# Two chunks spread per slot, a third taken from the slot before, and one-hots built on ScalarE in two more stages of a graph network

## Chip, cores and metric

The kernel runs on one core of a Trainium2 chip. The metric is device microseconds of the whole launch, lower is better. Medians are over the runs shown; the profile is one further execution.

## What is computed

A node table x of 100000 rows by 64 goes through four layers, all over the same 50000 edges. Before each layer h is the row-wise layer norm of x followed by a ReLU.

```
h = relu(norm(x));  x = x + sage(sage(h))            # two layers: h@W_self + (segment_sum(h[src], dst)/deg)@W_neigh + b, relu
h = relu(norm(x));  x = x + segment_sum(h[dst], src) # the other direction
h = relu(norm(x));  x = x + relu(sum_r segment_sum((h[src]@W[r]) of edges of type r, dst) + h@W_loop.T)
h = relu(norm(x));  x = x + segment_sum(h[src]*edge_weight, dst)
```

The arithmetic is fp32.

## The kernel before

**Layout.** The nodes are cut into NB = 196 blocks of 512 (128 partitions by C = 4). The stage `place_edges` sorts the edges twice, by dst (sort 0) and by src (sort 1), into T = 392 chunks of 128 edges each, and writes the sorted tables by indirect DMAs of GpSimd (line 150). Five calls of `phase` follow, one after the other: A and B are the two SAGE layers, C the sum by src, D the layer with eight relations, E the weighted sum. A, B, D and E use sort 0, C sort 1.

**Slots.** A phase walks over slots. A slot belongs to one block and looks at a window of K = 3 consecutive chunks of the sorted edges. A block whose edges lie in up to three chunks takes one slot; one with more takes further slots. `slots` works out for every slot its block, its first chunk, whether it continues a block (`keep`) and the offset of its block (`base`). The loop runs in iterations of U = 4 slots.

**Work of a slot.** GpSimd gathers the source rows of every chunk into `far`, 392 gathers in a phase, without ever waiting for a slot; `landed` counts groups of eight. VectorE makes `spread`: the rows of the slot's three chunks times the one-hot of the node's place among C = 4 (`spreading`, line 870). `place` is the one-hot of the node's row among 128, for three chunks. In A, B and D VectorE makes it with one instruction (line 861). In C and E, the `chained` phases, VectorE makes three differences `rel` (`relate`, line 852), and ScalarE makes the one-hot as relu(1 - |iota + rel|): three Abs and one Relu (`placing`, lines 760 and 765). TensorE multiplies `place` by `spread` three times into `ps_sum` (`front`, line 702); each fp32 product is two MATMUL rows in the trace. VectorE adds the result to `agg` (line 934), and the rest of the phase follows: in A `clamp`, `invert`, `average`, `add_own` on VectorE, `turn` and `product` on TensorE (lines 715, 722, 724), `evacuate` and `activate` on ScalarE (806, 812), and `store`, which issues two DMAs of 128 KB from ScalarE's queue (line 636). C stores one block by line 639 on ScalarE's queue and, for each pair of slots, two normed ones by line 649. In D the stores and loads are issued by SP; ScalarE has `kinds_evacuate`, `evacuate` and `receive`.

**Order.** Every engine runs its own list of stages, each with a lead in slots (`steps`). An engine works strictly in that order, and the DMA issues of an engine stand in the same list. ScalarE's list in A is activate (lead 1), evacuate (lead 2), store (lead 0); TensorE's is product (1), turn (2), front (5); VectorE's ends with spreading (5).

## Time and profile before

| | us |
|---|---|
| median of 3 runs | 4785.03 |
| lowest and highest | 4775.88, 4788.97 |
| the profiled execution | 4764.45 |
| its span | 4762.6 |
| granted TensorE clock, mean | 0.894 of full |

| engine | busy us | share |
|---|---|---|
| TensorE | 3394.0 | 71% |
| VectorE | 3852.9 | 81% |
| ScalarE | 1457.5 | 31% |
| GpSimd | 3229.0 | 68% |

The five phases are long loops of a steady rhythm, so a stretch of each, and the time of one slot in it, tell more than the shares of the whole span. A DMA issue on an engine's queue is not counted as busy; it is shown in the timeline as a row of that engine's queue (ACTq for ScalarE).

### The profile page before, as it was taken

Reading aid. Unit: us, or ns where it says so; the run is one execution under the profiler, and the core shown is the slowest. Engines: PE = TensorE matmul, PEld = TensorE weight load, DVE = VectorE, ACT = ScalarE, POOL = GpSimd, SP = SyncE. Lnnn points to the kernel's source line nnn. Section 1 sums busy time; section 2 is a strip of 40 time slices with the busy share of each in tenths; the row PEclk is TensorE's granted clock in tenths of the full one; section 3 lists DMA queues with packets and bytes.
Section 4 is the critical chain, followed back from the end, with each engine's and each line's share of the span. In section 5 each row is a group of like instructions: output and inputs, shape, how many; then the busy total and the mean of one; then the engine's idle time right before and its main releaser. Section 6 shows DMA issues by size and latency. Waiting matters only on the chain. (4 is left out here: it accounts for less than half of the span.)

```text
span 4762.6 us, 95567 instructions
## 1 busy us (share of the span) xinstructions
PE 3394.0 (71%) x16161; PEld 2445.2 (51%) x16161; DVE 3852.9 (81%) x9615; ACT 1457.5 (31%) x3623; POOL 3229.0 (68%) x2754
## 2 busy tenths in 40 slices
PE   4888888822999995555536555555999999467777
PEld 3444444411666663333324444444888888355556
DVE  6888887832999997999969888886888888477777
ACT  0222222200222220000005555553333333055556
POOL 2777777777888845777738888402888885277772
PEclk9777777766999998999979998997999999899999
DMA  1222222201555544555534444432444444244443
GB/s 41 90 87 92 90 94 85 85 11 50 150 147 150 148 140 120 158 159 161 163 92 122 123 123 123 116 102 83 118 122 123 123 122 117 83 107 116 112 117 115
DMA packets 536420, 533.49 MB, mean 112 GB/s; under 512 B 107794, under 2 KB 485906, under 8 KB 536340
## 3 DMA queue, kind: packets, MB, share of 16 engines
q1 hardware_dynamic: 255284, 252.16, 17.9%
q10 hardware_dynamic: 193248, 214.52, 13.1%
q0 software_dynamic: 87808, 66.01, 7.6%
q14 instruction: 62, 0.51, 0.0%
q8 instruction: 18, 0.29, 0.0%
HBM read 288.61 MB, written 243.70 MB: 112 GB/s over the span
## 5 line engine op out<-in xcount | busy, mean ns | idle before, releaser
L676 POOL DMA_INDIRECT far<-X,edges x784 | 910.5, 1161 | 433.0 <-issue 231.0
L676 POOL DMA_INDIRECT far<-Y,edges x784 | 918.5, 1172 | 331.0 <-issue 223.7
L676 POOL DMA_INDIRECT far<-H,edges x392 | 599.9, 1530 | 367.2 <-POOLq L47 248.1
L702 PE MATMUL B_ps_sum<-B_spread,B_place 128*128 128x256 f32 x1278 | 337.3, 402 | 297.4 <-DVE B_place L861 179.9
L150 POOL DMA_INDIRECT placed_dst<-load,row x392 | 400.8, 1022 | 189.1 <-issue 119.2
L150 POOL DMA_INDIRECT placed_src<-load,row x392 | 397.6, 1014 | 119.5 <-issue 119.5
L349 DVE SCALAR_TENSOR_TENSOR junk<-iota,blk,acc 128x208 f32<-128x208 f32 x784 | 332.7, 425 | 158.6 <-PE acc L211 136.8
L702 PEld LDWEIGHTS B_ps_sum<-B_spread,B_place 128*128 128x128 f32 x1278 | 231.4, 194 | 403.3 <-DVE B_place L861 236.7
L702 PE MATMUL A_ps_sum<-A_spread,A_place 128*128 128x260 f32 x1278 | 332.2, 396 | 142.6 <-DVE A_spread L870 135.0
L700 PE MATMUL C_ps_sum<-C_xb,ident 128*128 128x256 f32 x418 | 158.7, 465 | 369.1 <-issue 201.3
L702 PE MATMUL C_ps_sum<-C_spread,C_place 128*128 128x256 f32 x1254 | 346.7, 418 | 0.0
L702 PE MATMUL E_ps_sum<-E_spread,E_place 128*128 128x256 f32 x1278 | 332.5, 399 | 0.0
L702 PEld LDWEIGHTS A_ps_sum<-A_spread,A_place 128*128 128x128 f32 x1278 | 226.5, 190 | 193.5 <-issue 153.7
L702 PE MATMUL D_ps_sum<-D_spread,D_place 128*128 128x256 f32 x1278 | 312.5, 381 | 0.0
L700 PEld LDWEIGHTS C_ps_sum<-C_xb,ident 128*128 128x128 f32 x418 | 70.2, 210 | 458.0 <-issue 457.7
L191 PE MATMUL rows<-w_sage,turned 128*128 128x256 f32 x784 | 303.9, 524 | 0.0
L209 PE MATMUL acc<-block_hot,not_before 128*128 128x208 bf16 x782 | 230.9, 310 | 95.0 <-DVE junk L349 86.4
L700 PE MATMUL E_ps_sum<-E_xb,ident 128*128 128x256 f32 x426 | 148.5, 432 | 204.3 <-DVE E_spread L870 154.2
L702 PEld LDWEIGHTS C_ps_sum<-C_spread,C_place 128*128 128x128 f32 x1254 | 265.1, 211 | 44.2
L702 PEld LDWEIGHTS E_ps_sum<-E_spread,E_place 128*128 128x128 f32 x1278 | 257.8, 202 | 39.8
L812 ACT ACTIVATE A_made<-A_ps_mix 128x512 f32<-128x512 f32 x209 | 124.8, 597 | 463.9 <-PE A_ps_mix L724 463.9
L760 ACT ACTIVATE E_apart<-iota,E_rel 128x128 f32<-128x128 f32 x645 | 211.8, 391 | 150.1 <-issue 110.9
(250 smaller groups left out, 8251.7 us busy)
## 6 DMA issues: line engine op xcount, KB each, us to landing
D_hb<-H SPq DMA_DIRECT2D x216, 128.0 KB, 2.0
E_xb<-X SPq DMA_DIRECT2D x216, 128.0 KB
A_hb<-S SPq DMA_DIRECT2D x213, 128.0 KB, 2.2
B_hb<-S SPq DMA_DIRECT2D x213, 128.0 KB, 2.1
D_xb<-X SPq DMA_DIRECT2D x213, 128.0 KB
B_xb<-in_x SPq DMA_DIRECT2D x212, 128.0 KB
C_xb<-X SPq DMA_DIRECT2D x212, 128.0 KB
out_x<-E_agg ACTq DMA_DIRECT2D x210, 128.0 KB
```

What stands on the lines that cost most here:

```text
L150: nc.gpsimd.indirect_dma_start(out=io["tab"][a], out_offset=bass.IndirectOffsetOnAxis(ap=row[:, a, t:t + 1], axis=0), in_=load[a][:, t, :] ...
L191: mm = nc.tensor.matmul(out[:, k * 256:(k + 1) * 256], turned0[:, 2 * q + k, :], keepers["sage0"][:, :, :, :].rearrange("p c s d -> p (c s ...
L209: nc.tensor.matmul(acc[a][:, 0:NBP], not_before[:, :], hot[a][:, (c - 1) % G, :], start=False, stop=True, skip_group_check=True)
L349: v.scalar_tensor_tensor(out=junk[a][:, :], in0=iota[:, :], scalar=blk[a][:, bass.ds(t, 1)], in1=acc[a][:, 0:NBP], op0=ALU.is_equal, op1=A ...
L676: nc.gpsimd.indirect_dma_start(out=far[:, c, 0:D], out_offset=None, in_=io[rows_of][0:NB * BLK, :], in_offset=bass.IndirectOffsetOnAxis(ap ...
L700: nc.tensor.matmul(p[:, 0:W], ident[:, :], xb[:, u, :], start=True, stop=False)
L702: mm = nc.tensor.matmul(p[:, 0:sums], place[:, u % held, k, :], spread[:, u % 2, k, :, :].rearrange("p c d -> p (c d)"), start=(k == 0 and ...
L760: d = nc.scalar.activation(apart[:, u % 2, k, :], iota[:, 0:128], ACT.Abs, bias=rel[:, u, k:k + 1])
L812: nc.scalar.activation(made[:, u, :, :].rearrange("p s (c d) -> p c s d", d=D), ps_mix[u % 2][:, :].rearrange("p (c s d) -> p c s d", s=2, ...
```

## The change

A slot now spreads only the two chunks that it newly reaches. Its third chunk is the last one of the slot before, whose `spread` is still held, so `front` reads product k = 0 from `spread` of the slot before. `spread` and `place` get four buffers each. Which chunks a slot covers, and whether the chunk before it has edges of its block, is worked out anew in `slots`; where it has none, the first difference gets FAR added. The differences edges + base are written into `base` itself, once per sort: `relate` runs in A (for sort 0) and in C (for sort 1), and B, D and E read what A left. In A and D the one-hot `place` is now made by ScalarE, as in C and E; B keeps it on VectorE, as one comparison of two tensors. The memory of `kind_i` in D is shared with `by_kind`, and the column numbers of `edges` and `far` move by one or two.

```diff
-NCH = T + K
+NCH = T + 1
...
-SMAX = NB + -(-5 * T // 6)
+SMAX = NB + NPAIR + 2
...
+BY_ACT = ("A", "C", "D", "E",)
...
+                v.tensor_copy(chunk0[:, :], e_i[:, 0:NB])
+                link(v.tensor_copy(chunk1[:, :], e_i[:, 1:NB + 1]))
+                link(v.tensor_tensor(nslot[:, :], chunk1[:, :], chunk0[:, :], ALU.subtract))
+                link(v.tensor_scalar(s_i[:, :], nslot[:, :], 1.0, None, ALU.add))
+                link(v.tensor_scalar(s_i[:, :], s_i[:, :], 1, None, ALU.logical_shift_right))
+                link(v.tensor_scalar(nslot[:, :], s_i[:, :], 1.0, None, ALU.max))
+                link(v.scalar_tensor_tensor(out=floor_[:, :], in0=nslot[:, :], scalar=-2.0, in1=chunk1[:, :], op0=ALU.mult, op1=ALU.add))
+                link(v.tensor_scalar(floor_[:, :], floor_[:, :], 2.0, None, ALU.add))
+                link(v.tensor_tensor(joined[:, :], floor_[:, :], chunk0[:, :], ALU.subtract))
+                v.tensor_copy(chunk0[:, :], floor_[:, :])
+                v.tensor_scalar(joined[:, :], joined[:, :], 2.0, None, ALU.is_ge)
+                link(v.tensor_scalar(s_i[:, :], floor_[:, :], 1.0, None, ALU.add))
+                link(v.tensor_scalar(s_i[:, :], s_i[:, :], 1, None, ALU.logical_shift_right))
+                link(v.tensor_copy(floor_[:, :], s_i[:, :]))
...
+                link(v.scalar_tensor_tensor(out=came, in0=at, scalar=2.0, in1=came, op0=ALU.mult, op1=ALU.add))
+                link(v.tensor_tensor(came, came, went, ALU.min))
+                v.tensor_scalar(cols[:, 2, :], came, -1.0, 0.0, ALU.add, ALU.max)
+                link(v.tensor_tensor(both, both, cols[:, 4, :], ALU.mult))
+                link(v.scalar_tensor_tensor(out=both, in0=both, scalar=2.0, in1=cols[:, 4, :], op0=ALU.mult, op1=ALU.add))
+                v.tensor_scalar(cols[:, 3, :], both, -1.0, 3.0, ALU.mult, ALU.add)
...
-                    for f, out in enumerate((ids[a][:, 0, :], ids[a][:, 1, :], ids[a][:, 2, :]) if half == 0 else (keep[a][:, :], ids[a][:, 3, :], base[a][:, :])):
+                    for f, out in enumerate((ids[a][:, 0, :], ids[a][:, 1, :], ids[a][:, 2, :]) if half == 0 else (keep[a][:, :], ids[a][:, 3, :], base[a][:, :, 1])):
                         v.tensor_copy(out, rows[f][0:out.shape[0], 0:SROOM]).then_inc(rows_out, 1)
+                dve.wait_ge(rows_out, 6 * a + 6)
+                v.tensor_copy(base[a][:, :, 2], base[a][:, :, 1])
+                link(v.tensor_scalar(alone[:, :], keep[a][:, :], 2.0, None, ALU.is_ge))
+                v.scalar_tensor_tensor(out=base[a][:, :, 0], in0=alone[:, :], scalar=FAR, in1=base[a][:, :, 1], op0=ALU.mult, op1=ALU.add)
+                link(v.scalar_tensor_tensor(out=keep[a][:, :], in0=alone[:, :], scalar=-2.0, in1=keep[a][:, :], op0=ALU.mult, op1=ALU.add))
...
-        by_act = chained
+        relates = tag in ("A", "C")
+        by_act = tag in BY_ACT
         if by_act:
-            rel, apart = sb(q("rel"), [128, U, K]), sb(q("apart"), [128, 2, K, 128])
+            apart = sb(q("apart"), [128, 2, K, 128])
         else:
             behind = sb(q("behind"), [128, 128])
-        held = U if chained else 2
-        place = sb(q("place"), [128, held, K, 128])
-        spread = sb(q("spread"), [128, 2, K, C, wide_d])
+        place = sb(q("place"), [128, U, K, 128])
+        spread = sb(q("spread"), [128, U, K - 1, C, wide_d])
...
-                    mm = nc.tensor.matmul(p[:, 0:sums], place[:, u % held, k, :], spread[:, u % 2, k, :, :].rearrange("p c d -> p (c d)"),
+                    rows = spread[:, (u - 1) % U, 1, :, :] if k == 0 else spread[:, u, k - 1, :, :]
+                    mm = nc.tensor.matmul(p[:, 0:sums], place[:, u, k, :], rows.rearrange("p c d -> p (c d)"),
...
             def placing(n, u, r):
-                until(act, related[u], r + 1)
+                if relates:
+                    until(act, related[u], r + 1)
                 for k in range(K):
-                    d = nc.scalar.activation(apart[:, u % 2, k, :], iota[:, 0:128], ACT.Abs, bias=rel[:, u, k:k + 1])
+                    d = nc.scalar.activation(apart[:, u % 2, k, :], iota[:, 0:128], ACT.Abs, bias=base[:, bass.ds(n, 1), k:k + 1].rearrange("p a k -> p (a k)"))
                 d.then_inc(distance, 1)
                 until(act, summed[u], r)
...
             if relational:
-                steps(act, [(kinds_evacuate, 13, "pair"), (evacuate, 6), (receive, 12, "pair")])
+                steps(act, [(kinds_evacuate, 13, "pair"), (evacuate, 6), (receive, 12, "pair"), *([(placing, 7)] if by_act else [])])
             elif norm:
                 steps(act, [(root, 1), (squares, 2), (placing, 7), *of_edges, (store(act), 2), (store_normed(act), 0)])
             elif bias:
-                steps(act, [(activate, 1), (evacuate, 2), (store(act), 0)])
+                steps(act, [(activate, 1), (evacuate, 2), *([(placing, 7)] if by_act else []), (store(act), 0)])
             elif sage:
-                steps(act, [(store(act), 0)])
+                steps(act, [*([(placing, 7)] if by_act else []), (store(act), 0)])
...
             def relate(n, u, r):
                 if isinstance(n, int) and n < U:
                     load_chunk(n, u)
                 c0 = chunk_of(u)
-                until(dve, placed[u], r)
-                v.tensor_scalar(rel[:, u, :], edges[:, bass.ds(c0, K), 1:2].rearrange("p k w -> p (k w)"), base[:, bass.ds(n, 1)], None, ALU.add).then_inc(related[u], 1)
+                window = base[:, bass.ds(n, 1), :].rearrange("p a k -> p (a k)")
+                v.tensor_tensor(window, edges[:, bass.ds(c0, K), 1:2].rearrange("p k w -> p (k w)"), window, ALU.add).then_inc(related[u], 1)
             def spreading(n, u, r):
-                if isinstance(n, int) and n == 0 and not by_act:
+                if isinstance(n, int) and n == 0 and not relates:
                     load_chunk(n, u)
                 c0 = chunk_of(u)
-                w, c = before(u, r, 2)
+                w, c = before(u, r, 3)
                 until(dve, summed[w], c)
-                if not chained:
-                    v.scalar_tensor_tensor(out=place[:, u % 2, :, :], in0=edges[:, bass.ds(c0, K), 1:2].to_broadcast([128, K, 128]), scalar=base[:, bass.ds(n, 1)],
-                                           in1=behind[:, :].unsqueeze(1).to_broadcast([128, K, 128]), op0=ALU.add, op1=ALU.is_equal).then_inc(placed[u], 1)
+                if not by_act:
+                    if relates:
+                        until(dve, related[u], r + 1)
+                    v.tensor_tensor(place[:, u, :, :], base[:, bass.ds(n, 1), :].rearrange("p a k -> p (a k)").unsqueeze(2).to_broadcast([128, K, 128]),
+                                    behind[:, :].unsqueeze(1).to_broadcast([128, K, 128]), ALU.is_equal).then_inc(placed[u], 1)
                 if relational:
                     until(dve, received, n + U + 1)
                 elif u == 0:
                     until(dve, edge_scaled if edge_norm else landed, r + 2)
                     dve.sem_inc(taken, 1)
-                rows = far[:, bass.ds(c0, K), 0:wide_d].unsqueeze(2).to_broadcast([128, K, C, wide_d])
-                picks = hot[:, bass.ds(c0, K), :].unsqueeze(3).to_broadcast([128, K, C, wide_d])
-                v.tensor_tensor(spread[:, u % 2, :, :, :], rows, picks, ALU.mult).then_inc(spread_made[u], 1)
-                if by_act:
+                rows = far[:, bass.ds(c0, K - 1), 0:wide_d].unsqueeze(2).to_broadcast([128, K - 1, C, wide_d])
+                picks = hot[:, bass.ds(c0, K - 1), :].unsqueeze(3).to_broadcast([128, K - 1, C, wide_d])
+                v.tensor_tensor(spread[:, u, :, :, :], rows, picks, ALU.mult).then_inc(spread_made[u], 1)
+                if relates:
                     load_chunk(n + U, u)
...
+            v.memset(spread[:, U - 1, 1, :, :], 0.0).then_inc(primed, 1)
...
             if degrees:
-                steps(dve, [(add_up, 3), (clamp, 3), (add_own, 2), (invert, 3), (average, 3), (spreading, 5)])
+                steps(dve, [*([(relate, 8)] if relates else []), (add_up, 3), (clamp, 3), (add_own, 2), (invert, 3), (average, 3), (spreading, 5)])
             elif relational:
                 steps(dve, [(kinds, 14, "pair"), (add_up, 3), (choose, 10, "pair"), (mix, 1), (spreading, 5)])
             elif norm:
-                steps(dve, [(relate, 8), *early, (centre, 2), (variance, 1), (add_up, 3), *late, (total, 3), (reciprocal, 0), (last, 0), (spreading, 5)])
+                steps(dve, [*([(relate, 8)] if relates else []), *early, (centre, 2), (variance, 1), (add_up, 3), *late, (total, 3), (reciprocal, 0), (last, 0), (spreading, 5)])
             elif sage:
                 steps(dve, [(add_up, 3), (mix, 1), (average, 3), (add_own, 2), (spreading, 5)])
             else:
-                steps(dve, [(relate, 8), *early, (add_up, 3), *late, (spreading, 5)])
+                steps(dve, [*([(relate, 8)] if relates else []), *early, (add_up, 3), *late, (spreading, 5)])
...
-            "base": [sb(f"base{a}", [128, SROOM]) for a in range(2)],
+            "base": [sb(f"base{a}", [128, SROOM, K]) for a in range(2)],
```

## Rows read from the trace of the kernel before

**Rows 1.** Busy time in a steady stretch of A, then of C, then of D.

```profile
core 0: us, PE busy (x) PEld busy (x) DVE busy (x) ACT busy (x) POOL busy (x), PEclk, DMA share, GB/s
1300.00:1600.00 300.00, 297.60 (x1266) 204.87 (x1265) 290.31 (x682) 84.98 (x195) 240.88 (x195) 1.00 0.53 149
...
2550.00:3000.00 450.00, 262.63 (x936) 187.96 (x934) 399.37 (x789) 237.96 (x641) 360.71 (x293) 0.92 0.44 123
3400.00:3950.00 550.00, 517.07 (x3519) 463.68 (x3519) 469.19 (x1028) 191.60 (x588) 460.41 (x295) 1.00 0.43 122
```

**Rows 2.** By tile: first and last start of the placing matmuls of A and B.

```profile
L702 PE MATMUL A_ps_sum<-A_spread,A_place x1278: 382/383/772, 1159.2 to 1813.6; 128*128 128x260 f32 x183
...
L702 PE MATMUL B_ps_sum<-B_spread,B_place x1278: 379/379/791, 1841.8 to 2448.3; 128*128 128x256 f32 x183
```

**Rows 3.** Timeline of ScalarE in A, one slot: start, duration, queue or engine, instruction.

```profile
1500.92 0.60 ACT L812 ACTIVATE A_made<-A_ps_mix 128x512 f32<-128x512 f32 x1 [2.13 <-PE A_ps_mix L724]
1501.41 0.38 ACT L806 ACTIVATE A_turned<-A_ps_turn 128x256 f32<-128x256 f32 x1
1501.90 0.35 ACTq L636 DMA_DIRECT2D Y<-A_made  x1
1502.34 0.39 ACTq L636 DMA_DIRECT2D S<-A_made  x1
```

**Rows 4.** Timeline of TensorE in A, from one slot to the next.

```profile
1500.95 1.55 PE L702 MATMUL A_ps_sum<-A_spread,A_place 128*128 128x260 f32 x6
...
1503.95 0.46 PE L702 MATMUL A_ps_sum<-A_spread,A_place 128*128 128x260 f32 x1
```

**Rows 5.** Timeline of ScalarE in E.

```profile
4400.44 0.34 ACTq L639 DMA_DIRECT2D out_x<-E_agg  x1
4401.20 0.98 ACT L760 ACTIVATE E_apart<-iota,E_rel 128x128 f32<-128x128 f32 x3 [1.00 <-issue]
4402.21 0.52 ACT L765 ACTIVATE E_place<-E_apart 128x384 f32<-128x384 f32 x1
4402.98 0.34 ACTq L639 DMA_DIRECT2D out_x<-E_agg  x1
```

**Rows 6.** Timeline of ScalarE in C, two slots.

```profile
2801.06 0.30 ACT L776 ACTIVATE C_st<-C_st,eps 128x8 f32<-128x8 f32 x1 [3.12 <-issue]
...
2803.03 0.34 ACTq L639 DMA_DIRECT2D X<-C_agg  x1
2803.48 0.63 ACT L771 ACTIVATE C_sq<-C_xc 128x512 f32<-128x512 f32 x1 [0.68 <-issue]
2804.01 0.97 ACT L760 ACTIVATE C_apart<-iota,C_rel 128x128 f32<-128x128 f32 x3
...
2808.59 0.30 ACT L776 ACTIVATE C_st<-C_st,eps 128x8 f32<-128x8 f32 x1 [2.86 <-issue]
```

**Rows 7.** Groups of instructions by line, VectorE.

```profile
L870 DVE TENSOR_TENSOR B_spread<-far,B_hot 128x768 f32 x213 | 201.8, 947 | 28.8 <-POOLq L681 28.1 <-POOLq L683 0.5
...
L912 DVE TENSOR_TENSOR D_by_kind<-far,D_kind 128x512 f32 (+1 forms) x196 | 135.4, 691 | 127.2 <-PE D_ps_kind L735 108.5 <-POOLq L681 18.8
...
L861 DVE SCALAR_TENSOR_TENSOR B_place<-edges,base,B_behind 128x384 f32<-128x384 f32 x213 | 129.3, 607 | 1.2 <-issue 1.2
```

**Rows 8.** Groups by line, GpSimd: the gathers of B, then those of E.

```profile
L676 POOL DMA_INDIRECT far<-Y,edges x392 | 438.8, 1119 | 202.7 <-issue 114.0 <-POOLq L47 83.5 <-DMA far<-Y,edges 5.2
...
L676 POOL DMA_INDIRECT far<-X,edges x392 | 435.6, 1111 | 239.0 <-POOLq L47 119.8 <-issue 117.0 <-DMA far<-X,edges 2.1
```

**Rows 9.** Timeline of all engines in D: a gather and a spread.

```profile
3702.18 2.19 POOL L676 DMA_INDIRECT far<-H,edges  x1 [0.30 <-issue]
...
3702.61 0.95 DVE L870 TENSOR_TENSOR D_spread<-far,D_hot 128x768 f32 x1
```

**Rows 10.** By source line 787: the address steps of ScalarE ahead of its receives in D.

```profile
L787 ACTq FUSED_REGOPS  x352: 74/74/103, 3369.9 to 4026.2; - x176
```

**Rows 11.** By source line: the wait of VectorE ahead of phase A.

```profile
  PEq L47: 108.7, 1
```

More of the change, by code:

```diff
@@ L91, in place_edges @@
         row = sb("row", [128, 2, T], i32)
-        s_i, e_i, first_i = (sb(n, [128, NB + 1], i32) for n in ("s_i", "e_i", "first_i"))
-        first, nwin, stretched, nslot, shifted, floor_, slot0, slot1 = (
-            sb(n, [128, NB]) for n in ("first", "nwin", "stretched", "nslot", "shifted", "floor", "slot0", "slot1"))
+        s_i, e_i = sb("s_i", [128, NB], i32), sb("e_i", [128, NB + 1], i32)
+        chunk0, chunk1, joined, nslot, shifted, floor_, slot0, slot1 = (
+            sb(n, [128, NB]) for n in ("chunk0", "chunk1", "joined", "nslot", "shifted", "floor", "slot0", "slot1"))
+        alone = sb("alone", [128, SROOM])
         cols = sb("cols", [128, 6, J])
         aux = sb("aux", [128, 8, J])
-        aux_i = sb("aux_i", [128, 3, J], i32)
+        aux_i = sb("aux_i", [128, 1, J], i32)
         it_i = sb("it_i", [128, 1], i32)
@@ L433, in slots @@
                 for j in range(J):
-                    for k, table in ((1, slot0), (2, first), (3, nwin)):
+                    for k, table in ((1, slot0), (2, chunk0), (3, chunk1), (4, joined)):
                         link(v.scalar_tensor_tensor(out=junk[0][:, 0:NB], in0=iota[:, 0:NB], scalar=cols[:, 0, j:j + 1],
                                                     in1=table[:, :], op0=ALU.is_equal, op1=ALU.mult, accum_out=aux[:, k, j:j + 1]))
-                ends, at, chunk, wins, many, left, odd, real = (aux[:, k, :] for k in range(8))
+                ends, at, came, went, both, odd, left = (aux[:, k, :] for k in range(7))
@@ L438, in slots @@
                 link(v.tensor_tensor(at, pidx[:, :], at, ALU.subtract))
-                link(v.tensor_scalar(many, wins, 2.0, None, ALU.is_gt))
-                link(v.scalar_tensor_tensor(out=real, in0=many, scalar=1.0, in1=wins, op0=ALU.add, op1=ALU.mult))
-                link(v.tensor_tensor(real, at, real, ALU.is_ge))
-                link(v.tensor_copy(aux_i[:, 0, :], at))
-                v.tensor_scalar(aux_i[:, 1, :], aux_i[:, 0, :], 1, None, ALU.bitwise_and)
-                link(v.tensor_scalar(aux_i[:, 2, :], aux_i[:, 0, :], 1, None, ALU.logical_shift_right))
@@ L445, in slots @@
-                v.tensor_copy(odd, aux_i[:, 1, :])
-                link(v.tensor_copy(left, aux_i[:, 2, :]))
-                link(v.tensor_tensor(odd, odd, many, ALU.mult))
-                link(v.tensor_tensor(real, real, odd, ALU.max))
-                link(v.tensor_tensor(left, left, at, ALU.subtract))
-                link(v.tensor_tensor(left, left, many, ALU.mult))
-                link(v.tensor_tensor(left, left, at, ALU.add))
-                link(v.scalar_tensor_tensor(out=chunk, in0=left, scalar=float(K), in1=chunk, op0=ALU.mult, op1=ALU.add))
```

78 lines of the change are left out of this document (31 added, 47 removed).

## The prediction

> **What bounds the kernel now.** I read the page first: no engine is full over the span, so the kernel is a row of stages with different limits. Then a steady stretch of each phase [rows 1]: A has TensorE at 298 and VectorE at 290 of 300 us; C has VectorE at only 399 of 450; D has TensorE at 517 of 550. Then the pitch, the time from slot to slot. The placing matmuls are six to a slot, so 1278 are 213 slots, and first to last start gives 654.4/212 = 3.09 us in A and 606.5/212 = 2.86 in B [rows 2]. Last the timelines, to see what an engine that isn't "busy" does between its instructions.
>
> In A TensorE needs 3.00 us a slot when nothing holds it [rows 4]; VectorE holds it to 3.09. ScalarE has two short instructions and then two DMA issues, 0.35 and 0.39 us, which stand in its own queue and are not counted as busy [rows 3]. In C this matters most: from one C_st to the one two slots later are 7.53 us, 3.77 a slot, and the gaps between ScalarE's instructions are its own block-number loads and DMA issues: the first C_st says it came after 3.12 us of "issue", and C_sq starts 0.11 after the DMA issue ends (2803.37) [rows 6]. So ScalarE's queue, 53% "busy", sets C's pace. D is TensorE's, at 94%, with VectorE at 469 and ScalarE at 192 of 550 us [rows 1]. B is VectorE's, with the gathers close behind: 392 gathers at 1.12 us and 0.30 between them are 557 us of the phase's 606. E is the gathers': 1.11 + 0.30, 553 of 586 [rows 8]. The gathers run on GpSimd alone and wait for no slot.
>
> **The change part by part.**
>
> **Number of slots.** Counted by both rules from the seed's edges: sort 0 has 207 slots before and 208 after (12 blocks now need two), sort 1 has 201 and 203. In iterations of four both give 52 and 51, as before. TensorE still has three products a slot. So only what a slot costs can move.
>
> **A: the one-hot goes to ScalarE.** VectorE loses place (0.61 [rows 7] less its overlap with the next) and a third of spread, and gets a three-element relate: some 0.7 us off, to about 2.4 a slot. TensorE's 3.00 would then be next. But ScalarE's list becomes activate, evacuate, three Abs and a Relu, and the two DMA issues of the store behind them. I add starts, since these engines overlap instructions by 0.1: A_made to A_turned 0.49 [rows 3]; A_turned to the first Abs 0.28 (0.38 less the 0.10 by which an Abs starts before its forerunner's end: 2803.48 + 0.63 = 2804.11 against 2804.01) [rows 6]; first Abs to Relu 1.01 and Relu to DMA issue 0.77, since the block number is loaded only when the Relu has been handed over [rows 5]; first to second DMA issue 0.44 and the second 0.39 [rows 3]; then 0.11 to the next instruction [rows 6]; at the end of an iteration of four slots 0.42 in place of 0.11 (4400.78 to 4401.20) [rows 5], 0.08 a slot; and about 0.04 for the waits and counts ahead of A_made, an estimate. Sum 3.61 us. Every term is ScalarE's own, none waits for another engine. So the queue of ScalarE becomes the bound of A: (3.61 - 3.09) x 212 = **+110 us**. Low end: if the DMA issues run beside the Abs instructions, TensorE's 3.00 stays the pace, (3.00 - 3.09) x 212 = -19. High end: the bias of each Abs is now an address worked out from the slot's number; such a step takes ScalarE's queue 0.074 us where D has one already [rows 10]; if three of them, 0.22 a slot, are not hidden behind the instruction before, +45 more. I take them as hidden, because A_turned and each Abs run 0.3 or more meanwhile.
>
> **B: place stays, spread shrinks.** A two-tensor multiply of 768 elements is 947 ns, one of 512 is 691 (D_by_kind) [rows 7]: -0.26. The comparison now has two tensors and no per-partition scalar; bounds 0 and -0.06. VectorE would come to 2.54 a slot, -0.32 x 212 = -68 us. But the gathers are behind it, at 1.42 us each. A gather lasts 0.94 alone; in D one lasts 2.19, and it ends 0.81 after the spread ends (3702.61 + 0.95 = 3703.56; 3704.37) [rows 9]: it waited for VectorE's instruction. Shorter spreads let gathers through sooner. Floor: all at 0.94 + 0.30 is 486 us in place of 557, -71. Ceiling: none is let through sooner, 0. Two uncontended gathers need 2.48, as long as VectorE's new slot, so they will often just miss their gap; I take the middle, **-35 us**. The Trainium skill, "SBUF — State Buffer", section "SBUF: two separate sides", says that VectorE and GpSimd share one port pair under an exclusive lock, and that a VectorE instruction with two SBUF inputs holds it against a GpSimd operation that reads SBUF. The rows agree: 0.94 against 2.19.
>
> **C: ScalarE's list is unchanged.** VectorE gets 0.26 shorter a slot, but it waits for a queue that gets no shorter: **0 us**, bounds -8 (start and end of the phase) and +40 (three unhidden address steps, 0.2 x 204).
>
> **D: the one-hot goes to ScalarE here too**, but SP issues D's DMAs. ScalarE is busy 192 of 550 us [rows 1], 1.31 of 3.75 a slot; with 1.5 more it is 2.8, below TensorE's 3.75. The placing stands last in its list, behind evacuate and receive, so the next D_turned isn't behind it when the turn comes. If that cover failed, each 0.1 would cost 20 us. VectorE's relief helps nothing, it is at 85% and TensorE at 94%. **0 us**, bounds -10 and +20.
>
> **E: relate goes, spread shrinks.** The gathers bound it: 0.17 us over 0.94 each is 67 us in all, most of it waiting for spreads of 0.95. Taken by the squares of the lengths, four spreads and two 0.68 steps of the edge norm in four slots, 3.6 to 0.9, the spreads have 53 of it. The waiting of one who comes at random goes with the square of the length: (0.69/0.95)^2 = 0.53, so 25 of the 53 go: **-25 us**, bounds 0 and -67.
>
> **Sorting stage and starts.** `slots` has about as many short VectorE steps; behind them VectorE sits idle for 108.7 us, until the scatters of GpSimd are through [rows 11]. That hides it. If that cover were gone, a few us. Five short memsets: +1.
>
> **Sum** against the profiled execution (4764.45, of which the span is 4762.6): 110 - 35 + 0 + 0 - 25 + 1 = +51, so 4815. The median shown is 20.6 above that execution; I add the change to it: 4785 + 51 = **4836 us**, 1.1% slower.
>
> **The rivals.**
>
> *TensorE stays the pace of A.* That holds if ScalarE's queue issues the stores while its Abs instructions run. The rows speak against it: in E the DMA issue begins 0.25 after the Relu ends, and the next Abs begins after the issue [rows 5]. Then A is -19 and the sum -19 - 35 - 25 + 1 = -78: 4707 us, faster. It decides at ScalarE's sum of 3.00. The Trainium skill, "DMA: Bandwidth & Descriptors", section "Issuing engines are not separate DMA queues", says that an engine's time to start a DMA is usually small next to the DMA itself; by that rule one would leave the issues out, and this rival would follow. Chance 0.10.
>
> *The gathers take their whole bound in B and E.* -71 and -67 with A at +110: -27, 4758 us. For it speaks that the floor is only 0.94; against it that B's VectorE stays near full. Chance 0.08.
>
> *The addresses aren't hidden.* A +45 and C +40 more: 4921 us. Chance 0.08.
>
> *The change doesn't do what it says*, for instance a slot count that grows into another iteration: four slots of 3 to 4 us in a phase, within the forecast's range. It has no chance of its own.
>
> **How the numbers follow.** Forecast 0.74, rivals as above. The range: A between +85 and +140, B and E together between -100 and -20, C and D up to +20, gives 4768 to 4895; it holds most of the forecast's case and leaves out most of the first and third rival. About 0.3% (14 us) is what a measurement can tell. Faster by more than that 0.15 (first rival, half of the second and the forecast's low edge), within it 0.10, slower 0.75.
>
> **What the profile after would show.** Right: A's pitch near 3.6 with TensorE down to some 83% there and with ScalarE's idle time before A_made gone; C's pitch within 0.05 of before with VectorE less busy; D's pitch 3.75; B's below 2.75 with gathers under 1.35 us apart; E ending with its gathers. Wrong: ScalarE still waiting for A_ps_mix in A, or a pitch of A near 3.0; C following VectorE; D_turned late in D.

## The result, and the profile after

| | us, median | range | against before |
|---|---|---|---|
| before | 4784.8 | 4775.88 to 4788.97 | |
| changed | 4903.55 | 4899.43 to 4908.67 | 1.0249 [1.0236, 1.0262] |

The change made the kernel 118.75 us slower, 2.5%. The forecast was 4836 us and 1.1% slower: the direction is right, the time lies 8.6 us above the range's upper end.

The profiled execution took 4906.37 us, its span is 4904.6. The one of before had a span of 4762.6, so between the two traces there are 142.0 us to be placed. They are more than the 119 between the medians because the profiled execution of before lay 20.4 under this median, and that of the changed kernel 2.8 over its own. I measured every phase from the first to the last start of its placing matmuls (with the matmul of its own rows that opens a sum):

| stage | before | after | difference | forecast |
|---|---|---|---|---|
| A | 654.5 | 765.5 | +111.0 | +110 |
| B | 606.5 | 659.1 | **+52.6** | **-35** |
| C | 797.5 | 793.2 | -4.3 | 0 |
| D | 788.5 | 786.7 | -1.8 | 0 |
| E | 587.5 | 563.1 | -24.4 | -25 |
| sorting, and between phases | | | +8.9 | +1 |
| sum | | | +142.0 | +51 |

Nearly the whole miss is one line of this table, B. The phases can be read from the tile view of the changed kernel; the counts of placing matmuls are those of before, so no slot came or went [rows 2]:

```profile
L699 PE MATMUL A_ps_sum<-A_spread,A_place x1278: 382/383/773, 1164.5 to 1930.1; 128*128 128x260 f32 x183
L699 PE MATMUL B_ps_sum<-B_spread,B_place x1278: 379/379/792, 1961.0 to 2620.1; 128*128 128x256 f32 x183
L699 PE MATMUL C_ps_sum<-C_spread,C_place x1254: 379/379/634, 2660.8 to 3453.1; 128*128 128x256 f32 x180
L699 PE MATMUL D_ps_sum<-D_spread,D_place x1278: 379/379/634, 3500.2 to 4286.3; 128*128 128x256 f32 x183
```

The busy time of a steady stretch of A, B, C and D in the changed kernel, with the columns of [rows 1]:

```profile
core 0: us, PE busy (x) PEld busy (x) DVE busy (x) ACT busy (x) POOL busy (x), PEclk, DMA share, GB/s
1300.00:1600.00 300.00, 246.42 (x1078) 172.17 (x1076) 194.32 (x579) 186.07 (x494) 228.54 (x235) 1.00 0.48 134
2050.00:2450.00 400.00, 224.98 (x751) 153.24 (x752) 315.31 (x751) 0.00 (x0) 323.52 (x252) 0.88 0.50 144
2700.00:3150.00 450.00, 259.59 (x941) 185.69 (x942) 364.56 (x791) 240.56 (x646) 351.60 (x323) 0.92 0.44 126
3600.00:3950.00 350.00, 329.33 (x2244) 295.25 (x2243) 224.30 (x560) 252.53 (x750) 264.67 (x281) 1.00 0.49 132
```

In A TensorE and VectorE, both near 300 of 300 us before, are at 246 and 194, and ScalarE shows only 186: no engine is full, and still A is 111 us longer. The timeline of ScalarE in A, one slot and the start of the next, tells why:

```profile
1501.98 0.60 ACT L810 ACTIVATE A_made<-A_ps_mix 128x512 f32<-128x512 f32 x1 [1.20 <-issue]
1502.48 0.38 ACT L804 ACTIVATE A_turned<-A_ps_turn 128x256 f32<-128x256 f32 x1
1502.74 0.98 ACT L758 ACTIVATE A_apart<-iota,base 128x128 f32<-128x128 f32 x3
1503.75 0.52 ACT L763 ACTIVATE A_place<-A_apart 128x384 f32<-128x384 f32 x1
1504.52 0.34 ACTq L632 DMA_DIRECT2D Y<-A_made  x1
1504.95 0.39 ACTq L632 DMA_DIRECT2D S<-A_made  x1
1505.47 0.60 ACT L810 ACTIVATE A_made<-A_ps_mix 128x512 f32<-128x512 f32 x1 [1.20 <-issue]
```

In [rows 3] A_made had waited 2.13 us for a matmul of TensorE. Now the idle time before it is "issue" alone, its own queue. From A_made to A_made are 3.49 us. The four slots that begin at 1501.98 end at 1516.49, 3.63 a slot, where the sum had said 3.61.

The gathers of B, then of E, and B's two VectorE instructions, grouped by line in the changed kernel:

```profile
L672 POOL DMA_INDIRECT far<-Y,edges x392 | 499.4, 1274 | 412.2 <-POOLq L48 293.1 <-issue 117.0 <-DMA far<-Y,edges 2.1
L672 POOL DMA_INDIRECT far<-X,edges x392 | 408.2, 1041 | 463.8 <-POOLq L48 344.6 <-issue 114.6 <-DMA far<-X,edges 4.6
...
L870 DVE TENSOR_TENSOR B_spread<-far,B_hot 128x512 f32 x213 | 147.3, 692 | 120.7 <-POOLq L677 118.5 <-POOLq L679 2.0
L861 DVE TENSOR_TENSOR B_place<-base,B_behind 128x384 f32<-128x384 f32 x213 | 118.9, 558 | 1.1 <-issue 1.1
```

B_spread fell from 947 to 692 ns and B_place from 607 to 558 [rows 7], and that saved nothing: B's gathers rose from 1119 to 1274 ns each [rows 8], and B_spread now waits for them, 121 us in all where it waited 29. Steady gathers start 1.58 us apart (1.42 before), and 392 times 1.576 are 618 of the phase's 659 us. In E the same instruction, with the same shorter spread beside it, fell from 1111 to 1041.

The stretch of B was this before (columns as above), with a granted TensorE clock of 0.98 against 0.88 in the changed kernel:

```profile
1900.00:2300.00 400.00, 219.94 (x837) 150.33 (x835) 391.09 (x838) 0.00 (x0) 315.18 (x279) 0.98 0.56 160
```

The lower clock isn't what holds B. TensorE is busy 225 of 400 us there, and these are VectorE's waits in B of the changed kernel (us in total, times, longest); the 98.8 are waits for gathers, only the 12.0 for TensorE's sums:

```profile
DVE B_spread L870 <- POOLq L677: 98.8, 37, 5.2
DVE B_agg L934 <- issue: 13.3, 41, 0.4
DVE B_agg L934 <- PE B_ps_sum L699: 12.0, 28, 2.0
```

### The profile page after: what moved, and what is told of

Same layout as the page of the kernel before. It is cut to its first block and busy times, and to the rows that moved or that the text cites. A ratio compares the mean times of both kernels' runs of the same rounds, so it can differ in the third digit from the quotient of the medians.

```text
span 4904.6 us, 99134 instructions
## 1 busy us (share of the span) xinstructions
PE 3415.0 (70%) x16137; PEld 2470.3 (50%) x16137; DVE 3329.0 (68%) x9170; ACT 2057.6 (42%) x5343; POOL 2895.4 (59%) x2754
## 5 line engine op out<-in xcount | busy, mean ns | idle before, releaser
L672 POOL DMA_INDIRECT far<-X,edges x784 | 832.8, 1062 | 650.0 <-POOLq L48 411.7
L672 POOL DMA_INDIRECT far<-Y,edges x784 | 883.0, 1126 | 540.6 <-POOLq L48 302.3
L672 POOL DMA_INDIRECT far<-H,edges x392 | 374.4, 955 | 413.2 <-POOLq L48 294.0
L699 PE MATMUL B_ps_sum<-B_spread,B_place 128*128 128x256 f32 x1278 | 377.5, 439 | 312.6 <-issue 145.9
L699 PEld LDWEIGHTS B_ps_sum<-B_spread,B_place 128*128 128x128 f32 x1278 | 258.1, 216 | 432.0 <-issue 260.7
L699 PE MATMUL A_ps_sum<-A_spread,A_place 128*128 128x260 f32 x1278 | 317.3, 385 | 156.0 <-DVE A_spread L870 154.6
L793 ACT ACTIVATE C_edge_sq<-far 128x512 f32 (+1 forms) x49 | 30.1, 614 | 705.1 <-DVE far L885 705.1
L912 DVE TENSOR_TENSOR D_by_kind<-far,D_kind 128x512 f32 (+1 forms) x196 | 135.7, 693 | 273.5 <-PE D_ps_kind L732 253.1
L758 ACT ACTIVATE A_apart<-iota,base 128x128 f32<-128x128 f32 x645 | 210.5, 398 | 206.7 <-DVE base L850 206.7
```

The costliest lines, as they stand in the source:

```text
L672: nc.gpsimd.indirect_dma_start(out=far[:, c + 1, 0:D], out_offset=None, in_=io[rows_of][0:NB * BLK, :], in_offset=bass.IndirectOffsetOnAxi ...
L699: mm = nc.tensor.matmul(p[:, 0:sums], place[:, u, k, :], rows.rearrange("p c d -> p (c d)"), start=(k == 0 and not relational and not chai ...
L758: d = nc.scalar.activation(apart[:, u % 2, k, :], iota[:, 0:128], ACT.Abs, bias=base[:, bass.ds(n, 1), k:k + 1].rearrange("p a k -> p (a k)"))
L793: nc.scalar.activation(edge_sq[:, :, :], far[:, bass.ds(g * G + 1, G), 0:D], ACT.Square).then_inc(edge_squared, 1)
L912: v.tensor_tensor(by_kind[:, u % 2, :, :].rearrange("p k (r d) -> p k r d", d=D), far[:, bass.ds(m * 2 + 1, 2), 0:D].unsqueeze(2).to_broad ...
```

## The experiments

Times are medians, ratios are to the kernel before on the same chip. Its median was 4784.8 us beside the changed kernel and 4761 to 4777 beside the experiments, so a difference between an experiment's median and the changed kernel's 4903.55 is uncertain by some 20 us. The phases' own times carry the readings. The pitch is the mean time from one B_agg (A_agg and so on) to the next, over slots 5 to 150. `BY_ACT` lists the phases whose one-hot ScalarE makes. A line of `...` in a diff marks what is left out; declarations and waits at a phase's end are left out without one.

### A: which part of ScalarE's queue costs the 111 us

**The one-hot of A back on VectorE**, everything else as changed.

```diff
-BY_ACT = ("A", "C", "D", "E",)
+BY_ACT = ("C", "D", "E",)
```

> The changed kernel, with the one-hot of A made by VectorE again; relate stays in A. If ScalarE's queue sets A's pitch of 3.6 us, A goes back to TensorE's 3.0 (3.00 to 3.10) and the kernel takes 110 to 130 us less than the changed one, some 4780. If A's pitch comes from the products that read the spread of the slot before, or from the buffers, it stays at 3.6 and the time at 4900.

Measured: 4754.91 us, ratio 0.995 [0.993, 0.9969], 149 us under the changed kernel; A takes 618.3 us, 147 less, and B 653.2. In steady A:

```profile
core 0: us, PE busy (x) PEld busy (x) DVE busy (x) ACT busy (x) POOL busy (x), PEclk, DMA share, GB/s
1300.00:1600.00 300.00, 300.00 (x1341) 214.22 (x1340) 281.16 (x825) 89.81 (x206) 233.37 (x219) 1.00 0.56 159
```

So the one-hot on ScalarE is the whole loss of A, and more. TensorE is now the pace, and its slot is 2.91 us, not the 3.00 that I had read from [rows 4]; there are 1341 matmuls in 300 us where there were 1266 [rows 1]. So a busy share of 298 of 300 us didn't mean that TensorE was at its own pace. That it waited for VectorE (290 of 300 us) is the likely reading, but no wait of it is in the profile.

**A's two stores issued by SP**, the one-hot left on ScalarE.

```diff
-                       *([(store(sp), 0)] if relational else [])])
+                       *([(store(sp), 0)] if relational or bias else [])])
...
-                steps(act, [(activate, 1), (evacuate, 2), *([(placing, 7)] if by_act else []), (store(act), 0)])
+                steps(act, [(activate, 1), (evacuate, 2), *([(placing, 7)] if by_act else [])])
```

> The changed kernel, with the two DMA issues of A's store on SP's queue in place of ScalarE's; the one-hot stays on ScalarE. If DMA issues count in ScalarE's queue as my sum had it, ScalarE needs 0.49 + 0.28 + 1.01 + 0.53 and the wait steps, some 2.4 us, TensorE's 3.0 becomes the pitch, and the kernel takes about 120 us less. If the issues run beside the Abs instructions and something else makes the 3.6, nothing changes.

Measured: 4781.5 us, ratio 1.0007 [0.9996, 1.0019]; A takes 642.1 us with a pitch of 3.02, 123 less than in the changed kernel. ScalarE in A of this kernel, one slot and the next A_made:

```profile
1503.27 0.60 ACT L810 ACTIVATE A_made<-A_ps_mix 128x512 f32<-128x512 f32 x1 [0.72 <-PE A_ps_mix L721]
1503.76 0.38 ACT L804 ACTIVATE A_turned<-A_ps_turn 128x256 f32<-128x256 f32 x1
1504.02 0.98 ACT L758 ACTIVATE A_apart<-iota,base 128x128 f32<-128x128 f32 x3
1505.03 0.52 ACT L763 ACTIVATE A_place<-A_apart 128x384 f32<-128x384 f32 x1
1506.18 0.60 ACT L810 ACTIVATE A_made<-A_ps_mix 128x512 f32<-128x512 f32 x1 [0.62 <-PE A_ps_mix L721]
```

The same four instructions, at the same distances, but the one released by TensorE again. Two DMA issues, neither of them "busy" time, were the difference between an engine with room and the bound of the phase. What keeps this pitch 0.11 above the 2.91 of the run before, no run shows. This also settles the first rival: the issues don't run beside the Abs instructions.

### B: what holds the gathers longer

A gather that VectorE doesn't hold lasts 0.94 us. A held one is longer, and ends 0.82 us after the end of one of VectorE's instructions, which tells where it got in. The point between two VectorE instructions that follow each other without a pause is called a seam here. A held gather is let in at one seam, and has been passed over at those that came after it asked and before that one.

**The one-hot of B on ScalarE too**, so that VectorE has no B_place.

```diff
-BY_ACT = ("A", "C", "D", "E",)
+BY_ACT = ("A", "B", "C", "D", "E",)
```

> The changed kernel, with B's one-hot on ScalarE as well. Theory of the gathers: B is held by gathers that wait for VectorE's instructions with two SBUF inputs, now 1.58 us apart; without place VectorE has gaps, the gathers come to 1.28 to 1.35 apart, B's pitch to 2.5 to 2.7, and the kernel takes 90 to 130 us less. If B is slowed by the products that read the spread of the slot before, B's pitch stays near 3.1.

Measured: 4815.51 us, ratio 1.0074 [1.0052, 1.0096]; B takes 570.5 us at a pitch of 2.74, with gathers 1.37 us apart. B is 89 us shorter than in the changed kernel, though VectorE, which it takes work from, was busy only 315 of 400 us there. The granted clock in B is 0.91 here (2000 to 2200), hardly above the changed kernel's 0.88, so the clock doesn't make the 3.18. The gathers and the pitch end just outside what was expected (1.28 to 1.35, 2.5 to 2.7).

**B without its gathers.** It leaves out B's 392 gathers.

```diff
-            for g in range(NG):
+            for g in range(0 if tag == "B" else NG):
...
-            pool.wait_ge(gathered[(NG - 1) % U], ((NG - 1) // U + 1) * 16 * G)
+            if tag != "B":
+                pool.wait_ge(gathered[(NG - 1) % U], ((NG - 1) // U + 1) * 16 * G)
```

> The changed kernel without the 392 gathers of B (its sums are then of A's rows). If the gathers hold B, B's pitch falls from 3.18 to VectorE's own 2.47 and the kernel takes 140 to 160 us less. If B is held by something in the slot itself, by the products that need the slot before or by TensorE's clock, the pitch stays above 3.0.

Measured: 4747.6 us, ratio 0.9972 [0.9956, 0.9987]; B takes 524.4 us, 135 less, at a pitch of 2.47. VectorE is busy 350.00 of 350 us there, so 2.47 is its own slot (the prediction had 2.54). What lies between 2.47 and the changed kernel's 3.18 is the gathers. Neither the products that need the slot before nor TensorE hold B.

**A pad in B's VectorE slot**: a one-input reduction of 208 elements, 0.36 us long, some 0.28 in a chain, behind each B_spread.

```diff
+        if tag == "B":
+            pad, padded = sb(q("pad"), [128, U]), sem(q("padded"))
...
+                if tag == "B":
+                    until(dve, padded, n)
+                    v.tensor_reduce(pad[:, u:u + 1], iota[:, 0:NBP], AX.X, ALU.add).then_inc(padded, 1)
```

> The changed kernel, with one more VectorE instruction in every slot of B, a reduction of 208 elements with one input, about 0.28 us, right after the spread; it computes nothing that is used. Theory of the gathers: the slot of VectorE grows from 2.47 to 2.75, two gathers fit into it again with one release after the spread and one before place, the gathers come to 1.38 to 1.42 apart and B's pitch falls from 3.1 to about 2.8: the kernel takes 50 to 70 us less though it does more work. Rival (VectorE's own work or the order of stages makes the 3.1): B's pitch grows by 0 to 0.28 and the time by up to 60 us.

Measured: 4946.97 us, ratio 1.0351 [1.0328, 1.0374]; B takes 705.7 us, 47 more instead of 50 to 70 less. This is where my first theory fell. It was the one that the prediction named in passing: two free gathers (2.48 us) just miss a slot of 2.5, so a slot of 2.8 should let both in. The gathers of this kernel were 1.68 us apart. The rival of the expectation, VectorE's own work or the order of the stages, had forecast such a time (up to 60 us more), but the run without gathers rules it out. So a longer slot doesn't let both gathers in. In front of B_place 20 held gathers were let in over slots 5 to 150, and 90 passed.

**A pad of 8 elements in its place** (the diff is against the kernel just above), some 0.07 us, to see whether it is the exact moment at which a gather comes to the seam.

```diff
-                    v.tensor_reduce(pad[:, u:u + 1], iota[:, 0:NBP], AX.X, ALU.add).then_inc(padded, 1)
+                    v.tensor_reduce(pad[:, u:u + 1], iota[:, 0:8], AX.X, ALU.add).then_inc(padded, 1)
```

> The changed kernel with place as the change has it and a reduction of only 8 elements after each spread of B, which shifts everything behind it by 0.06 to 0.1 us. Theory of the moment: in the changed kernel a gather let in at the end of a spread comes back 1.13 us later, 0.27 before the end of whole_sum, and is passed over; 0.07 later is a free moment, the gathers come to 1.3 to 1.4 apart, B's pitch to 2.6 to 2.8, 80 to 100 us less. Theory of the form: pitch 3.2 or more, no gain.

Measured: 4918.94 us, ratio 1.0315 [1.0283, 1.0347]; B 669.8 us, pitch 3.24, gathers 1.60 apart. It moves nothing for the better, so a shift of 0.07 us isn't it either; in front of B_place 20 were let in and 84 passed.

What the timelines say, then. This is the kernel before, VectorE and GpSimd in B, start and duration:

```profile
2200.64 0.41 DVE L959 TENSOR_TENSOR B_whole_sum<-B_mean,B_hb 128x256 f32<-128x256 f32 x1
2200.97 0.60 DVE L861 SCALAR_TENSOR_TENSOR B_place<-edges,base,B_behind 128x384 f32<-128x384 f32 x1
...
2200.77 1.10 POOL L676 DMA_INDIRECT far<-Y,edges  x1 [0.30 <-issue]
```

And this the changed one:

```profile
2307.60 0.42 DVE L959 TENSOR_TENSOR B_whole_sum<-B_mean,B_hb 128x256 f32<-128x256 f32 x1
2307.75 2.16 POOL L672 DMA_INDIRECT far<-Y,edges  x1 [0.30 <-issue]
2307.94 0.56 DVE L861 TENSOR_TENSOR B_place<-base,B_behind 128x384 f32<-128x384 f32 x1
2308.41 0.69 DVE L870 TENSOR_TENSOR B_spread<-far,B_hot 128x512 f32 x1
2309.01 0.48 DVE L934 SCALAR_TENSOR_TENSOR B_agg<-B_agg,keep,B_ps_sum 128x256 f32<-128x256 f32 x1
```

Both gathers start some 0.14 us into B_whole_sum. Before, the gather ends at 2201.87, which is 0.82 after that instruction's end (2200.64 + 0.41 = 2201.05): it got in at the seam in front of B_place. In the changed kernel it ends at 2309.91, and B_whole_sum ended at 2308.02, B_place at 2308.50, B_spread at 2309.10. The last is 0.81 earlier. It was passed over at two seams. Worked out in the same way for the gathers that were held, over steady B:

| kernel | in front of B_place: let in / passed | B_place's form | gathers apart | pitch |
|---|---|---|---|---|
| before | 151 / 8 | per-partition scalar | 1.42 | 2.88 |
| changed | 14 / 91 | two tensors, no scalar | 1.58 | 3.18 |

In both kernels the seam in front of B_agg lets in every held gather that comes to it (140 before and 101 after, over slots 5 to 150, none passed). B_agg has a per-partition scalar too, `keep`, and one of its inputs, `ps_sum`, is in PSUM.

So the third theory: what changed is the form of B_place. With a per-partition scalar as operand it opens the seam in front of it, as two bare tensors it doesn't.

**B_place in the old form**, with a scalar operand that is zero; all data and the result are as in the changed kernel.

```diff
-            behind = sb(q("behind"), [128, 128])
+            behind, zero = sb(q("behind"), [128, 128]), sb(q("zero"), [128, 1])
...
-                    v.tensor_tensor(place[:, u, :, :], base[:, bass.ds(n, 1), :].rearrange("p a k -> p (a k)").unsqueeze(2).to_broadcast([128, K, 128]),
-                                    behind[:, :].unsqueeze(1).to_broadcast([128, K, 128]), ALU.is_equal).then_inc(placed[u], 1)
+                    v.scalar_tensor_tensor(out=place[:, u, :, :], in0=base[:, bass.ds(n, 1), :].rearrange("p a k -> p (a k)").unsqueeze(2).to_broadcast([128, K, 128]), scalar=zero[:, 0:1],
+                                           in1=behind[:, :].unsqueeze(1).to_broadcast([128, K, 128]), op0=ALU.add, op1=ALU.is_equal).then_inc(placed[u], 1)
```

> The changed kernel with B's place in the form of before: one instruction of 384 elements with a per-partition scalar (here a zero), 0.61 us in place of 0.55. It tells what in B's change costs the gathers their openings. If it is the new form of place, which gathers pass over in front of and behind it, their interval goes back to 1.42 and B's pitch to 2.8, 50 to 60 us less. If it is the length of the slot (2.53 with this form, two gathers need 2.48), the gathers stay near 1.58 and the time within 20 us of the changed kernel.

Measured: 4803.92 us, ratio 1.0081 [1.0064, 1.0098], 100 us under the changed kernel; B takes 558.9 us, 100 less than changed and 48 less than before. Groups by line in B, and the timeline:

```profile
L672 POOL DMA_INDIRECT far<-Y,edges x392 | 397.5, 1014 | 412.0 <-POOLq L48 292.9 <-issue 118.2 <-DMA far<-Y,edges 0.9
...
L870 DVE TENSOR_TENSOR B_spread<-far,B_hot 128x512 f32 x213 | 145.2, 682 | 22.7 <-POOLq L677 21.6 <-POOLq L679 1.0
L861 DVE SCALAR_TENSOR_TENSOR B_place<-base,B_zero,B_behind 128x384 f32<-128x384 f32 x213 | 129.4, 608 | 1.1 <-issue 1.1
```

```profile
2202.93 0.41 DVE L959 TENSOR_TENSOR B_whole_sum<-B_mean,B_hb 128x256 f32<-128x256 f32 x1
2203.18 0.98 POOL L672 DMA_INDIRECT far<-Y,edges  x1 [0.30 <-issue]
2203.26 0.61 DVE L861 SCALAR_TENSOR_TENSOR B_place<-base,B_zero,B_behind 128x384 f32<-128x384 f32 x1
```

One instruction became 50 ns longer, and the phase 100 us shorter, twice what was expected. The gathers fell to 1014 ns, and the wait of B_spread for them from 121 to 23 us. The gather of the timeline ends at 2204.16, 0.82 behind B_whole_sum's end (2203.34). In front of B_place 128 held gathers were let in and none was passed.

**The same opcode with a constant 0.0 in place of the operand**, to part the opcode from its scalar (the diff is against the kernel just above).

```diff
-                    v.scalar_tensor_tensor(out=place[:, u, :, :], in0=base[:, bass.ds(n, 1), :].rearrange("p a k -> p (a k)").unsqueeze(2).to_broadcast([128, K, 128]), scalar=zero[:, 0:1],
+                    v.scalar_tensor_tensor(out=place[:, u, :, :], in0=base[:, bass.ds(n, 1), :].rearrange("p a k -> p (a k)").unsqueeze(2).to_broadcast([128, K, 128]), scalar=0.0,
```

> As b_place_stt, with the constant 0.0 in place of the per-partition zero. If the scalar operand opens the seam in front of place to the gathers, B is back at a pitch of 3.1 to 3.2 and the kernel at 4900; if the opcode does, B stays at 2.6 and the kernel at 4804.

Measured: 4904.7 us, ratio 1.0285 [1.0252, 1.0318]; B 655.3 us, pitch 3.16, gathers 1.57 apart, 14 let in and 81 passed in front of B_place: close to the changed kernel in every number. By line, in B:

```profile
L672 POOL DMA_INDIRECT far<-Y,edges x392 | 495.3, 1264 | 411.2 <-POOLq L48 292.0 <-issue 117.0 <-DMA far<-Y,edges 2.1
...
L861 DVE SCALAR_TENSOR_TENSOR B_place<-base,B_behind 128x384 f32<-128x384 f32 x213 | 116.8, 549 | 1.1 <-issue 1.1
```

The opcode is that of before, and doesn't help. The operand that is read per partition is what opens the seam. It also makes B_place 59 ns longer, but a slot longer by about as much, that of the pad of 8 elements, leaves the seam shut.

**The old form and the pad together**, as a second test of the form against the length of the slot.

```diff
+                    v.scalar_tensor_tensor(out=place[:, u, :, :], in0=base[:, bass.ds(n, 1), :].rearrange("p a k -> p (a k)").unsqueeze(2).to_broadcast([128, K, 128]), scalar=zero[:, 0:1],
...
+                    v.tensor_reduce(pad[:, u:u + 1], iota[:, 0:NBP], AX.X, ALU.add).then_inc(padded, 1)
```

> b_place_stt with the reduction of 208 elements of b_pad (0.28 us) in every slot of B. Theory of the form: place with a per-partition scalar stays open to the gathers, VectorE's slot of 2.81 sets the pitch, 2.81 to 2.85. Theory of the moment: with the reduction the gathers come to the seam in front of whole_sum at the same moment as in b_pad, are passed over there, and the pitch goes above 3.0.

Measured: 4865.28 us, ratio 1.0202 [1.0171, 1.0234]; B 619.9 us, pitch 2.90, gathers 1.46 apart. With the same pad the form takes 86 us off B (705.7 to 619.9), so it works at either length. The pitch lies between the two forecasts (2.81 to 2.85, and above 3.0), so the form isn't all. The pad itself costs 61 us (558.9 to 619.9), as much as 0.28 us on each of 213 slots. Here the seam in front of B_place isn't always open with the operand either: over slots 5 to 150 it let in 118 and passed 11. In front of B_whole_sum only 2 were let in. How many were passed there can't be told: most gathers come within hundredths of a us of that seam.

### D, and C

**The one-hot of D back on VectorE.**

```diff
-BY_ACT = ("A", "C", "D", "E",)
+BY_ACT = ("A", "C", "E",)
```

> The changed kernel with D's one-hot on VectorE again. My account has D held by TensorE at 3.75 with either: within 10 us of the changed kernel, D's pitch 3.75, while the gathers of D come later again (1.25 apart now). Rival: the move of D's one-hot bought or cost something in D that the phase's sum hides: a pitch off by more than 0.05.

Measured: 4902.16 us, ratio 1.0295 [1.0274, 1.0315], 1.4 us from the changed kernel's median. (The kernel before was 4761.22 beside this run, hence the higher ratio.) D takes 788.1 us against 786.7, though its gathers now start 1.28 us apart where they had 1.25. That step of the change neither costs nor gives, as the cover in the prediction said.

**A version that draws the consequences**: A's one-hot on VectorE, B's on ScalarE, and C's store of normed rows issued by SP.

```diff
-BY_ACT = ("A", "C", "D", "E",)
+BY_ACT = ("B", "C", "D", "E",)
...
-                       *([(store(sp), 0)] if relational else [])])
+                       *([(store(sp), 0)] if relational else []),
+                       *([(store_normed(sp), 0)] if norm else [])])
...
-                steps(act, [(root, 1), (squares, 2), (placing, 7), *of_edges, (store(act), 2), (store_normed(act), 0)])
+                steps(act, [(root, 1), (squares, 2), (placing, 7), *of_edges, (store(act), 2)])
```

> A version put together from what the runs showed: the changed kernel with A's one-hot on VectorE, B's on ScalarE, and in C the two normed stores of a pair of slots issued by SP in place of ScalarE. From the changed kernel 149 us less for A and 88 for B as measured. For C: if ScalarE's queue sets its pitch of 3.82, taking 1.1 us of issue a slot from it leaves VectorE's 3.1 to 3.5 (its 365 of 450 us busy), 60 to 130 us less; if C is held by VectorE and its latencies, C stays at 3.8. So about 4550 to 4610 by the first, 4670 by the second.

Measured: **4566.19 us, ratio 0.9585 [0.9569, 0.9601]**, 4.2% faster than the kernel before. A 618.3, B 568.2, C 692.9, D 788.2, E 565.3 us. C, in which nothing but the store moved against the changed kernel, is 100 us shorter. By tile, then ScalarE's waits from 2500 to 3000 (what waited for what: us in total, times, longest):

```profile
L702 PE MATMUL C_ps_sum<-C_spread,C_place x1254: 378/379/635, 2423.1 to 3115.1; 128*128 128x256 f32 x180
```

```profile
ACT C_st L777 <- DVE C_st L998: 152.8, 74, 3.1
ACT C_sq L772 <- DVE C_xc L992: 44.1, 73, 0.7
```

The changed kernel has these two instructions as well, in its waits from 2700 to 3150, but put down to "issue":

```profile
ACT C_st L774 <- issue: 173.7, 59, 3.1
ACT C_sq L769 <- issue: 33.9, 59, 0.7
```

There ScalarE's own queue kept them back, here they wait for VectorE. VectorE is now the fullest engine of C with 406 of 450 us (2550 to 3000), but not full; what makes up the rest of the new pitch of 3.41, no run shows.

**The same with the old form in A and B** in place of B's one-hot on ScalarE. C's store is moved as above.

```diff
-BY_ACT = ("A", "C", "D", "E",)
+BY_ACT = ("C", "D", "E",)
...
+                    v.scalar_tensor_tensor(out=place[:, u, :, :], in0=base[:, bass.ds(n, 1), :].rearrange("p a k -> p (a k)").unsqueeze(2).to_broadcast([128, K, 128]), scalar=zero[:, 0:1],
```

> The version put together before, but with B's one-hot on VectorE too and place in the form with a per-partition scalar in A and B. B was 559 us with that form and 568 with ScalarE; A's pitch is TensorE's 2.91 either way. From 4566: 0 to 15 us less. If the form costs A something, A's pitch rises above 2.95.

Measured: 4568.16 us, ratio 0.9579 [0.9553, 0.9604], the same time. B is 9.5 us shorter than in the version above (558.7), A 14 longer (632.2, pitch 2.98). A pitch above 2.95 was the sign for a form that costs A something: the operand that gives B its seam is no gain in A.

## Why the prediction was right or wrong

**A, right.** The sum of ScalarE's queue was 3.61 us a slot, and the pitch is 3.62 (3.63 over the four slots above); A grew by 111.0 for 110. Its terms hold one by one in the timeline after: A_made to A_turned 0.50 (0.49), A_turned to the Abs 0.26 (0.28), to the Relu 1.01 (1.01), to the first DMA issue 0.77 (0.77), to the second 0.43 (0.44), and to the next A_made 0.52 (0.50). The addresses of the Abs are hidden, as I took them; the third rival is out. The first rival is out too: it needed a queue of 3.00 us or less. The prediction set against this term what the Trainium skill says in "DMA: Bandwidth & Descriptors", section "Issuing engines are not separate DMA queues", that the time to start a DMA is usually small next to the DMA itself. The traces agree with the sentence as such: 0.34 to 0.41 us on ScalarE's queue, against 1.9 us from issue to landing for C's store H of the same size. What doesn't follow from it is that the start can be left out: here it stands in a queue that is the pace, and moving two of them away took 123 us off A.

**C and D, right.** C shortened by 4.3 us although VectorE lost 35 us of work in 450, because ScalarE's queue, not VectorE, sets its pace; the run with one DMA issue a slot moved away, which made C 100 us shorter, shows it. D stays with TensorE: 786.7 us with the one-hot on ScalarE, 788.1 without.

**E, right in size.** -24.4 for -25, with gathers of 1041 ns for 1111. No run here took E apart, so the split by squares of lengths remains an estimate that came out, perhaps by luck.

**B, the step that failed.** The prediction priced the new form of B_place by its duration alone, "The comparison now has two tensors and no per-partition scalar; bounds 0 and -0.06", and put the ceiling of the gathers at "none is let through sooner, 0". The duration was right: 607 to 558 ns. The ceiling was wrong: gathers can also be let through *later*. The same operand whose loss I had priced at up to 0.06 us a slot had given the gathers their opening in front of B_place (151 times in steady B). Without it a gather that comes there mostly waits through B_place (91 of 105), often through B_spread too, and B became 52.6 us longer. With the operand put back, and nothing else, B is 47.6 us shorter than before, the forecast's sign, a little more than its -35 and inside its bounds of 0 and -71. So the step on the spread had its direction and bounds right, though -35 was only their middle, and the effect of the form, 100 us, was not in the sum at all. In the trace of before there was a sign of it: B's gathers took 1.1 us beside an engine that was busy 391 of 400 us, so they had to get in at a seam, while those of D waited through the whole of D_spread for 2.19 us [rows 9]. I read the second and didn't ask at which seam the first got in.

Two gathers that need 2.48 us, and so "just miss their gap" in a slot of 2.54, was a wrong picture as well: a slot made longer by 0.28 us made B worse in both forms.

**The range.** Its parts don't add up to it: 140 for A, -20 for B and E, 20 for C and D and 1 on top of 4785 are 4926, not 4895. The measured time lies below that sum, but not for the forecast's reason: B and E together came to +28.2, outside their -100 to -20.

**The sorting stage and the starts, +8.9 for +1.** The last scatter of the sorting stage ends at 1131.9 us, 5.5 later than before; the rest are gaps between the phases. No run looked into it.

**TensorE's 3.00 in A** was 2.91. Nothing in the sum hung on it, but the first rival's price did, and so did the size of what the one-hot costs in A: 147 us against the kernel with it on VectorE.

**Open.** Why a seam in front of an instruction without a scalar operand is taken at times (14 of 105 here) and mostly not. The seam between B_place and B_spread, also in front of two bare tensors, let in 37 and passed 61 in the changed kernel. With the operand and the pad of 208 elements, gathers were passed over in front of B_place as well (11 of 129). The operand decides the large effect, but it is no full rule of which seam opens.

## What to carry to other kernels

Add up an engine's queue, not its busy time: a DMA issue with the load of its block number ahead of it was some 0.77 us behind a Relu here, and moving such issues to SP gave 123 us in A and 100 in C. Where GpSimd gathers beside a VectorE that is always busy, ask at which seam of VectorE's chain the gathers get in, and see to it that an edit there keeps that seam: the form of one instruction was worth 100 us here in B, its duration 10 (50 ns in each of 213 slots), and in A the same form cost 14. A bound of "no gain" is not the worst case of a shared resource; leave room for a loss.

## What the runs showed that I had not expected

- A gather held by VectorE ends 0.82 us after the instruction that held it, and one that isn't held lasts 0.94. That VectorE's instructions with two inputs in SBUF hold it agrees with the Trainium skill, "SBUF — State Buffer", "SBUF: two separate sides". Back-to-back instructions don't let it in at each seam: in front of B_place 128 of 128 held gathers got in with a per-partition scalar as third operand (118 of 129 where a pad stood behind B_spread), 14 of 105 without, and 14 of 95 with the same opcode and a constant.
- That operand costs 59 ns on 384 elements (608 against 549 ns) and took 96 us off B (655.3 to 558.9).
- A busy share near 100% didn't mean full pace: in A TensorE did 1341 matmuls at 300.00 of 300 us busy, and only 1266 at 297.60, both at a granted clock of 1.00.
